# New order tables and score banks for a fused attention and expert kernel

**Profile.** The page is one execution under the profiler, slowest core; times in us unless marked ns, Lnnn a source line. Parts: engine busy times, 40 slices in busy tenths (PEclk is TensorE's granted clock), DMA queues, the critical chain, the costliest instruction groups (busy, mean ns, idle before and its releaser), DMA issues.

```text
span 1059.6 us, 18686 instructions
## 1 busy us (share of the span) xinstructions
PE 976.6 (92%) x5208; PEld 641.4 (61%) x5208; DVE 747.3 (71%) x1653; ACT 812.7 (77%) x1913; POOL 263.8 (25%) x318
## 2 busy tenths in 40 slices
PE   3798999999999999899999998999999996698996
PEld 2564467656765665566656665666566535567775
DVE  5745646875787678757875787678766788787654
ACT  3688988898899889988998799879988997233431
POOL 6002200420042004200420042004201007454663
PEclk9799999999999999999999999999999998799999
DMA  6334323432453235324532453245324259144542
GB/s 214 95 92 112 81 66 97 139 89 68 112 141 90 70 103 144 87 62 110 141 85 70 108 144 85 69 106 146 88 66 130 79 171 355 51 130 138 163 135 75
DMA packets 70884, 119.37 MB, mean 113 GB/s; under 512 B 17854, under 2 KB 18878, under 8 KB 70656
## 3 DMA queue, kind: packets, MB, share of 16 engines
q1 hardware_dynamic: 64544, 99.49, 33.9%
q0 software_dynamic: 6240, 18.68, 5.5%
HBM read 50.42 MB, written 18.66 MB: 65 GB/s over the span
## 4 chain that ended last, share of the span: by engine, by line
PE 67%; ACT 9%; issue 7%; DVE 6%; DMA 4%; SPq 3%; POOL 2%; DVEq 0%; POOLq 0%; ACTq 0%
PE jb L489 10%; PE jb L532 10%; PE jb L490 10%; PE jb L491 10%; PE hb L522 9%; PE sc L512 9%; PE sc L673 6%; ACT jb L707 5%; ACT probs L695 2%; SPq L452 2%; DVE maxima L819 1%; DVE e_lo L836 1%; PE hb L659 1%; PE jb L603 1%; DMA tiles_room<-rows,late_room 1%
## 5 line engine op out<-in xcount | busy, mean ns | idle before, releaser
L819 DVE TENSOR_REDUCE maxima<-jb 128x1 f32<-128x512 f32 x512 | 336.1, 686 | 111.2 <-PE jb L532 108.9
L707 ACT ACTIVATE jb<-jb,maxima 128x512 f32<-128x512 f32 x512 | 341.4, 676 | 42.6 <-DVE maxima L819 39.3
L695 ACT ACTIVATE probs<-sc 128x512 f32<-128x512 f32 x512 | 284.1, 605 | 38.6 <-PE sc L512 28.4
L532 PE MATMUL jb<-k_stack,q_stack 96*128 96x512 f32 x512 | 207.5, 434 | 25.3 <-ACT jb L707 10.1
L512 PE MATMUL sc<-q_stack,k_stack 98*128 98x512 f32 x512 | 182.7, 420 | 3.1 <-ACT probs L695 1.7
L532 PEld LDWEIGHTS jb<-k_stack,q_stack 96*128 96x128 f32 x512 | 95.8, 191 | 110.2 <-ACT jb L707 58.7
L522 PE MATMUL hb<-probs,values 128*32 128x512 f32 x1024 | 137.2, 609 | 0.9 <-ACT probs L695 0.7
L512 PEld LDWEIGHTS sc<-q_stack,k_stack 98*128 98x128 f32 x512 | 93.5, 189 | 68.0 <-ACT probs L695 36.1
L707 ACT ACTIVATION_READ_ACCUMULATOR jb<-jb,maxima 128x1 f32 x512 | 111.8, 218 | 0.0
L1104 POOL TENSOR_TENSOR stage<-stage,gbo 128x512 f32<-128x512 f32 x31 | 41.6, 1341 | 255.5 <-DMA stage<-in_x 255.5
L1096 POOL TENSOR_TENSOR row<-rt,tiny 128x2 f32<-128x2 f32 x15 | 12.7, 846 | 259.5 <-DVE rt L901 259.5
(11 more groups left out here) (228 smaller groups left out, 1743.7 us busy)
## 6 DMA issues: line engine op xcount, KB each, us to landing
k_stack<-k_hi SPq DMA_DIRECT2D x256, 64.0 KB, 2.0
q_stack<-q_hi SPq DMA_DIRECT2D x256, 64.0 KB, 2.0
stage<-in_x SPq DMA_DIRECT2D x63, 256.0 KB, 3.0
stage<-in_ctx_t SPq DMA_DIRECT2D x32, 256.0 KB, 3.2
k_stack<-k_lo SPq DMA_DIRECT2D x128, 64.0 KB, 2.0
q_stack<-q_lo SPq DMA_DIRECT2D x128, 64.0 KB, 2.0
e_lo<-in_ew SPq DMA_DIRECT2D x8, 1024.0 KB, 11.1
rows<-row SPq DMA_DIRECT2D x30, 257.5 KB, 3.3
```

The lines of the kernel that those rows point to most:

```text
L532: nc.tensor.matmul(jbs[j][:], q_stack[g % 2][0:MAXROW, n * P:(n + 1) * P], k_stack[g % 2][0:MAXROW, h * S:(h + 1) * S], start=True, stop=T ...
L695: nc.scalar.activation(probs[:, kt % 2, h, :], scs[(16 * g + n) % NSC][:], ACT.Exp)\
L707: nc.scalar.activation(jbs[j][:], jbs[j][:], ACT.Exp, bias=maxima[g % 2][:, n:n + 1], accum_out=row_sums[g % 2][:, n:n + 1]).then_inc(s["m ...
L819: nc.vector.tensor_reduce(maxima[g % 2][:, n:n + 1], jbs[j][:], AX.X, ALU.max, negate=True)\
```

**Starting point.**

| what | value |
|---|---|
| median of 3 runs | 1056.29 us (1055.73 to 1058.09) |
| the profiled execution | 1061.36 us, its span 1059.6 us |
| TensorE matmuls busy | 976.6 us (92%) |
| ScalarE busy | 812.7 us (77%) |
| VectorE busy | 747.3 us (71%) |
| GpSimd busy | 263.8 us (25%) |

**Reference program.**

```python
Q, K, V = query @ Wq.T + bq, key @ Wk.T + bk, value @ Wv.T + bv   # 16 heads of 32
scores = jnp.einsum('bhqd,bhkd->bhqk', Q, K) / jnp.sqrt(32)
ctx = softmax(scores) @ V
x = x + jnp.tanh(g_xattn[0]) * (ctx @ Wo.T + bo)      # query = layernorm(x), key = value = ctx_1024
...
probs = softmax(layernorm(x) @ router_w + router_b)
gate, idx = jnp.max(probs, -1), jnp.argmax(probs, -1)
x = x + jnp.tanh(g_ffn[0]) * gate[:, None] * (layernorm(x) @ expert_w[idx] + expert_b[idx])
```

**Modification.** All five engines' entries in the four order tables are laid anew, and so are the digits that pick the jb bank of each item. The set of items in each table stays the same, and so do the code of each item, the buffers and the semaphores. In places an item is moved from one side of others to the other: in the opening TensorE does K before the first transpose T4, the closing has the split LO0 after W3 and W7, and in the body TensorE's first item of a group's score pass (1S0, 2S0, 3S0, 0S0) stands some items further behind the MT of its group. The core of the diff; the rest of each table is changed in the same manner.

```diff
 ORDER = {
-        "1SQ0 1SK0 1SK1 1SQ1 ~~RW2 ~~RW3 1SQ2 1SQ3 1SK2 1SK3 ^DC0 2SQ0 2SQ1 2SK0 2SQ3 2SK2 1MD 2SQ2 2SK1 2SK3 ^DC1 ~RW0 ^DC2",
+        "1SQ3 1SQ0 1SK0 1SQ1 1SK1 ~~RW2 1SQ2 1SK2 ^DC0 1SK3 ^DC1 2SQ0 ~~RW3 2SQ1 2SK0 ^DC2 2SQ3 2SK2 1MD 2SQ2 2SK1 2SK3 ~RW1",
...
     "PE": [
-        "1M12 ~OP1 ~OPb1 1M13 V3 Vb3 ~OPc1 1M14 1M15 ~OPd1 Vc3 Vd3 2M0 ~RT0 ~RT1 0P2 1MT ~RL0 0P3 3Q 3Qb 2M1 2M2 1S0 1S1 1S2",
-        "3Qc 3Qd ~RC0 1S3 3K 3Kb 1S4 1S5 1S6 3Kc 3Kd 1S7 2M3 1S8 1P0 ~LI0 1S9 2M4 1S10 1S11 2M5 2M6 1S12 1S13 2M7 2M8 2M9",
-        "1P1 2M10 2M11 ~OP2 2M12 ~OPb2 2M13 ~OPc2 2M14 1S14 2M15 ~OPd2 ~OP3 3M0 ~OPb3 3M1 1S15 2MT ~OPc3 ~OPd3 3M2 3M3 1P2",
-        "2S0 2S1 1P3 2S2 2S3 ^T4 3M4 2S4 2S5 3M5 2S6 ~RT2 3M6 3M7 2P0 2S7 2S8 3M8 ^T5 2S9 3M9 3M10 2P1 3M11 ^T6 3M12 ^T7",
-        "2S10 2S11 3M13 3M14 ^0Q 3M15 ^0Qb ^0Qc ^0Qd ~RT3 3MT 2S12 ^0K ^0Kb 2S13 2S14 2S15 ^0Kc ^0Kd 3S0 3S1 3S2 2P2 ~RL1",
-        "2P3 3S3 3S4 3S5 ^1Q 3S6 ^0M0 3S7 ^0M1 ^0M2 3P0 3S8 ^0M3 ^1Qb ^0M4 3S9 3S10 ^0M5 ^1Qc ^0M6 3S11 3P1 ^0M7 ^0M8 3S12",
+        "~OP1 ~OPb1 1M12 1M13 1M14 ~OPc1 ~OPd1 V3 1M15 Vb3 Vc3 Vd3 ~RT0 ~RT1 0P2 2M0 1MT ~RL0 0P3 2M1 2M2 3Q 3Qb 3Qc 1S0",
+        "~RC0 1S1 1S2 3Qd 1S3 1S4 3K 3Kb 1S5 1S6 1S7 3Kc 3Kd 2M3 ~LI0 1P0 1S8 2M4 1S9 1S10 2M5 2M6 2M7 1S11 1S12 1P1 2M8",
+        "~OP2 2M9 2M10 1S13 ~OPb2 2M11 1S14 2M12 2M13 2M14 ~OPc2 2M15 ~OPd2 ~OP3 3M0 2MT 3M1 ~OPb3 1S15 3M2 3M3 ~OPc3 ~OPd3",
+        "1P2 2S0 2S1 ^T4 1P3 2S2 2S3 ~RT2 3M4 2S4 2S5 2S6 3M5 3M6 3M7 2S7 2S8 2P0 ^T5 3M8 3M9 3M10 2P1 ^T6 3M11 ^T7 3M12 2S9",
+        "2S10 2S11 3M13 3M14 ^0Q 3M15 ^0Qb ^0Qc ^0Qd ~RT3 3MT ^0K 2S12 2S13 ^0Kb ^0Kc ^0Kd 2S14 2P2 2S15 3S0 3S1 2P3 ~RL1",
+        "3S2 3S3 3S4 3S5 ^1Q 3S6 3S7 ^0M0 ^0M1 ^0M2 3P0 ^0M3 3S8 ^1Qb 3S9 ^1Qc ^0M4 3S10 3S11 ^0M5 ^0M6 3P1 3S12 ^0M7 ^1Qd",
...
 OPENING = {
-        "^DC0 ^DC1 ^DC2 LW1 LC ^DC3 ^DX0 LW0 ^DX1 ^DX2 LW2 ^DX3 ^0SK1 ^0SK0 LW3 ^0SK3 ^0SK2 ^0SQ0 ^0SQ1 ^0SQ2 ^0SQ3 ^0MD",
+        "^DC0 ^DC1 LW1 ^DC2 LC ^DC3 ^DX0 LW0 ^DX3 ^DX1 ^DX2 LW2 ^0SK1 ^0SK2 LW3 ^0SK0 ^0SK3 ^0SQ0 ^0SQ1 ^0SQ2 ^0SQ3 ^0MD",
...
     "PE": [
-        "CS ^T4 ^0K ^0Kb ^0Kc ^T5 ^0Kd ^T6 ^T7 ^0Q ^0Qb ^0Qc ^0Qd ^1Q ^1Qb ^1Qc ^1Qd ^0M0 ^0M1 ^0M2 ^0M3 ^0M4 ^0M5 ^0M6 ^0M7",
+        "CS ^0K ^0Kb ^0Kc ^0Kd ^T4 ^T5 ^T6 ^T7 ^1Q ^0Q ^0Qb ^0Qc ^0Qd ^1Qb ^1Qc ^1Qd ^0M0 ^0M1 ^0M2 ^0M3 ^0M4 ^0M5 ^0M6 ^0M7",
...
 CLOSING = {
...
     ],
     "PE": [
-        "~OP0 ~OPb0 ~OPc0 ~OPd0 ~OP2 ~OP1 ~OP3 ~OPb3 ~OPb2 ~OPb1 ~OPc1 ~OPd1 ~OPc2 ~OPc3 ~OPd2 ~OPd3 TO0 ~RT0 ~RT1 ~RT2 ~RL0",
+        "~OP2 ~OPb2 ~OPc2 ~OP0 ~OP1 ~OPb1 ~OPb0 ~OPc0 ~OPd0 ~OPc1 ~OPd1 ~OPd2 ~OP3 ~RT0 ~RT1 ~OPb3 ~OPc3 ~RT2 TO0 ~OPd3 ~RL0",
...
     "DVE": [
-        "~OP2 ~OP3 W3 LO0 W7 LO1 LO2 ~RS0 ~RG0 FI0 LO3 LO4 FI1 ~LR2 ~LR3 FI2 FI3 LO5 ~RC0 LO6 FI4 LO7 FI5 FI6 LO8 ~LI0 ~RS1",
+        "~OP2 W3 W7 LO0 ~OP3 ~RS0 LO1 ~LR2 LO2 ~RG0 FI0 LO3 FI1 ~LR3 LO4 FI2 FI3 LO5 ~RC0 LO6 FI4 ~LI0 LO7 FI5 FI6 LO8 ~RS1",
...
 BANK_TABLE = [
-    "012310231031031031201203120103210320301301",
+    "012301230230230230123023023210321032013203",
...
```

More of the change, by code:

```diff
@@ L34 @@
     "SP": [
-        "1SQ0 1SK0 1SK1 1SQ1 ~~RW2 ~~RW3 1SQ2 1SQ3 1SK2 1SK3 ^DC0 2SQ0 2SQ1 2SK0 2SQ3 2SK2 1MD 2SQ2 2SK1 2SK3 ^DC1 ~RW0 ^DC2",
-        "^DC3 ~RW1 3SK0 ~DR2 3SQ0 ~DR3 ^DX0 3SK1 ^DX1 2MD 3SQ1 ^DX2 3SQ2 ^DX3 3SK2 3SQ3 3SK3 DR0 3MD ^0SQ0 ^0SQ1 ^0SK0 ^0SK1",
-        "^0SQ2 ^0SK2 ^0SQ3 ^0SK3 ^0MD DR1",
+        "1SQ3 1SQ0 1SK0 1SQ1 1SK1 ~~RW2 1SQ2 1SK2 ^DC0 1SK3 ^DC1 2SQ0 ~~RW3 2SQ1 2SK0 ^DC2 2SQ3 2SK2 1MD 2SQ2 2SK1 2SK3 ~RW1",
+        "^DC3 ~DR2 3SK0 ~RW0 3SQ0 ~DR3 ^DX0 3SK1 ^DX1 2MD 3SQ1 ^DX2 3SQ2 ^DX3 3SK2 3SQ3 3SK3 DR0 3MD ^0SQ0 ^0SQ1 ^0SK0 ^0SK1",
+        "^0SQ2 ^0SK2 ^0SQ3 ^0SK3 DR1 ^0MD",
     ],
     "PE": [
[10 rows of a table removed]
[10 rows of a table added]
     ],
     "ACT": [
[8 rows of a table removed]
[8 rows of a table added]
     ],
     "DVE": [
[5 rows of a table removed]
[5 rows of a table added]
     ],
     "POOL": [
-        "C3 ~~OP2 ~~OP3 LX0 LX1 LX2 LX3 ~OP0 ~~LR1 ~OP1 ~LR0 ^C0 ^C1 ^C2",
+        "C3 ~~OP2 ~~OP3 LX0 LX1 LX2 LX3 ~~LR1 ~OP0 ~OP1 ~LR0 ^C0 ^C1 ^C2",
     ],
@@ L100 @@
     "SP": [
-        "1SQ1 1SK0 1SQ0 1SQ3 1SK1 ~~RW3 1SQ2 ~~RW2 ~DR2 1SK2 1SK3 ~DR3 2SQ0 2SQ1 2SK0 2SK2 2SK1 DR0 2SK3 1MD 2SQ2 2SQ3 3SK0",
-        "3SQ0 3SQ1 3SQ2 2MD 3SK1 ~RW1 ~RW0 3SQ3 3SK2 3SK3 3MD",
+        "1SQ1 1SK0 1SQ0 1SK2 ~~RW2 1SK1 1SQ3 1SQ2 1SK3 2SQ0 ~~RW3 ~DR3 2SQ2 2SK0 ~DR2 2SK1 2SK3 2SK2 2SQ1 1MD 2SQ3 3SQ0 3SQ1",
+        "DR0 3SK0 3SK1 ~RW1 2MD ~RW0 3SK3 3SQ3 3SQ2 3SK2 3MD",
     ],
     "PE": [
[6 rows of a table removed]
[6 rows of a table added]
     ],
     "ACT": [
[5 rows of a table removed]
[5 rows of a table added]
     ],
     "DVE": [
[3 rows of a table removed]
[3 rows of a table added]
     ],
     "POOL": [
-        "C3 ~~OP2 ~~OP3 LX0 LX1 LX2 LX3 ~~LR1 ~OP0 ~OP1 ~OP2 ~LR0 ~OP3",
+        "C3 ~~OP2 LX0 ~~OP3 LX1 LX2 LX3 ~~LR1 ~OP0 ~OP1 ~OP2 ~LR0 ~OP3",
     ],
@@ L130 @@
     "SP": [
-        "~DR2 W3 W0 ~~RW3 W1 W6 ~~RW2 ~DR1 ~DR3 W2 W4 W5 W7 EB ~RW0 ~RW1 ~RW3 ~RW2",
+        "~DR1 W1 W6 W0 ~~RW2 W4 ~DR2 ~~RW3 ~DR3 W7 W2 W3 W5 EB ~RW1 ~RW0 ~RW2 ~RW3",
     ],
     "PE": [
[3 rows of a table removed]
[3 rows of a table added]
         "TO25 Y24 TO26 Y25 TO27 Y26 TO28 Y27 TO29 Y28 TO30 Y29 TO31 Y30 TO32 Y31 TO33 Y32 TO34 Y33 TO35 Y34 TO36 Y35 TO37",
@@ L160 @@
 BANK_TABLE = [
-    "012310231031031031201203120103210320301301",
-    "3201321301203102310231023102031201230120310213023012012012012301201231301201202013213",
-    "21032021031031231201320132013213210021032023102310213201303210310310310321031032021023023020231031",
-    "03210203213213010320132013201301302230213231023120321302101320120120120132012013032031031030312012",
-    "01320301321321020130213021302102103310321312031230132103202130230230230213023021013012012010123023",
-    "02130102132132032012301230123023021102130103210312013021323012312312312301231230201203203202031231",
-    "23012023013013213203120312031231230023012021302103201230131203103103103120310312320321321323210310",
-    "31203231201201301321032103210310312231203230123021320312010321021021021032102103132130130131302102",
-    "10321310320320320321021302132132132121231012301230130123",
-    "012302012310230",
+    "012301230230230230123023023210321032013203",
+    "2103210230123021302130213021032102103203120312032013013013013201201200320120120102302",
+    "30210231203102313020312031231231203023012012031023102310212301201201201230130130023201021021012312",
+    "31201230213012303123102310210210231321302302310312031203101230130130130123023023312130310310301201",
+    "20130123102301232012031203103103120210231231203201320132030123023023023012312312201023203203230130",
+    "13023012031230121301320132032032013103120120132130213021323012312312312301201201130312132132123023",
+    "02312301320123010230213021321321302302310310321320132013212031231231231203103103320231321321312012",
+    "01231203210312030120132013213213201021032032013012301230131203103103103120320320012103013013013213",
+    "21301320303203023102013013013013010103120321032103210231",
+    "023122302103120",
 ]
```

**Effect.** The kernel now needs 3.2% more time.

| | median | runs | ratio to the kernel before |
|---|---|---|---|
| before, beside it | 1057.73 us | 8 (1054.87 to 1060.87) | |
| changed | 1092.21 us | 8 (1089.04 to 1094.97) | 1.0325 (95% interval 1.0305 to 1.0345) |

What follows compares the result with a forecast made beforehand. The prediction took TensorE to bound the kernel in the repeated bodies. Its terms, 8 (landings) - 3 (longer runs) + 2 (opening) - 2 (closing), summed to 5 us less: 1051.0 us, range 1040 to 1061.

Steps and rivals of the forecast that it cites:

- At most 19.6 us of open gaps can be taken out: Repeated bodies, 175 to 865 us: TensorE is busy 670.36 of 690 us, so reordering can remove at most 19.6 us.
- 8 us less from landings: Stack landings: one to three more items between a stack's last write and its first reader save 8 us of TensorE waits.
- the 3.1 us: Max-pass matmul's wait for a landing of q_lo in its stack, whole run; counted as gained, 3.1 us.
- a third of the 11.8 us: Weight loads' waits before landings of max_rows and q_lo, 60 to 860 us, mostly hidden; some 4 us counted as gained.
- knock-on waits: Further waits that follow from the landing waits; 1 us counted as gained.
- I give 3 us back for longer runs: Score and max-pass matmuls in longer runs, against three score banks, four others and a busy ScalarE: 3 us lost.
- The sentence on the strongest other side: Eight bodies: longer score-matmul runs starve VectorE and ScalarE in turn, about 1 us more each, 1064 us; slower 0.26.
- 2 us gained in the opening: Start: first K projection goes ahead of the first transposes, where TensorE waits 7.2 us for GpSimd; 2 us gained.
- 2 us lost in the closing: Closing: VectorE's first split of gathered rows, waited for 17.9 us, now stands behind both expert-weight splits; about 2 us lost.

**Why the prediction was wrong.**

The prediction was 1051 us, range 1040 to 1061, 60% for faster; measured were 1092.2 us, 3.25% slower than the kernel before.

**Main cause.** The new body order (the tables of all five engines, with its bank digits) makes each of the six full bodies 2.9 us longer (108.2 against 105.3 us, 17.5 us in all) and the first one 5.0 us, of a span that grew by 32.1 us. With the whole body table and its banks put back as before, and all the rest left new, the kernel took 1076.8 us, about 15 us less, and the full bodies fell to 105.7 us at the same granted clock of 0.99. The body order is the largest single part and not the whole: some 20 us over the kernel before remained in that run, most of it in the opening and in LAST.

How the body order costs this is shown in part. It puts other work between a stack's last landing and the first matmul that reads it, and in a stretch of each body, from the middle of group 2's max pass to the end of group 3's, ScalarE has hardly a pause (busy for 27.13 of 28.06 us in the kernel before). There the changed kernel has ScalarE wait 1.45 us in each full body for the first score matmul of group 2, and takes 29.94 us for the stretch. With one such delay put into the kernel before (the probability matmul 1P3 ahead of the score matmuls 2S0 and 2S1 on TensorE, 3ME3 behind 2E0 and 2E1 on ScalarE) it took 1068.96 against 1058.68 us, about 1 us a body. With the stretch of ten items around that place put back on TensorE and its partners on ScalarE, that wait was gone, and 0.7 us a body came back. So a delay at this place can cost time, but it is a minor part of the 2.9 us; for the rest only the whole table was undone, and its cause within the order stays open.

**"At most 19.6 us of open gaps can be taken out."** This was meant as a bound on a gain. It says nothing of what a new order can add, and the open gaps of TensorE understate its waits: with matmul records of 0.39 us at 0.23 us spacing, 10.7 of the full bodies' 17.5 us appeared as more busy time.

**"8 us less from landings" (the 3.1 us, a third of the 11.8 us, and knock-on waits).** No such gain can be seen in the time. The first half of this step happened: the weight loads' wait for max_rows went from 9.7 to 3.1 us, and the one for q_lo, 2.1 us, went away. With the old body order back, those waits returned (9.4 and 1.4 us) and the kernel was some 15 us faster. So the term of 8 us was not borne out; what the shorter waits are worth by themselves no run separates. The Trainium skill ("DMA: Bandwidth & Descriptors", Rules for kernel authors) says to issue the DMA early, compute, and wait on its semaphore late. The trace agrees that the wait shrinks by it, from 9.7 to 3.1 us. Here that did not make the kernel faster: in the one place tested in the old kernel, work put ahead of the score matmuls, with ScalarE's order moved to fit, cost 1.0%.

**"I give 3 us back for longer runs."** This is the step that failed most, by size. It was the only term for what the new body order costs: ScalarE's load of 602 in 690 us was quoted, and then the price was set at 3 us for the kernel. The body order cost 15 us by the times, and 19.7 us over seven bodies when the profiles with the new and with the old order are set side by side. The sentence on the strongest other side had it at 8 us, 1064 us. An average load of 87% was read as room everywhere, where the trace has a stretch of 28 us in which ScalarE is idle for 0.93 us. The reason that the prediction gave, longer runs of score and max-pass matmuls, is not borne out as it stands: with three runs of max-pass matmuls broken up, and one transpose put back, the kernel took 1097.49 us and no less than the changed one. The four jb banks were waited for longer (TensorE's waits for ScalarE's exponential, which frees one, rose from 10.1 to 16.3 us); by the times at which the banks came free, the best digit at each wait would have won 0.02 us a body.

**"2 us gained in the opening."** It lost 6.2 us, and the start 0.7. TensorE did K first as forecast, but VectorE's table has the K split ahead of the second tile's layer-norm statistics. It stood 3.73 us for the K projection before it took up, at 21.39 us, a tile that the kernel before had dealt with at 16.00 us. VectorE, changed kernel, then before:

```profile
20.72 0.75 DVE L844 SCALAR_TENSOR_TENSOR k_lo<-jb,bias,k_hi 128x512 fp32r<-128x512 f32 x1 [3.73 <-ACT k_hi L724]
21.39 0.68 DVE L851 BATCH_NORM_STATS2 rt<-stage 128x6 f32<-128x512 f32 x1
```

```profile
16.00 0.69 DVE L851 BATCH_NORM_STATS2 rt<-stage 128x6 f32<-128x512 f32 x1 [0.82 <-DMA stage<-in_x]
```

So the first Q matmul started at 31.72 in place of 28.14 us. The transposes' wait for GpSimd, 7.2 us before, stayed at 6.6. With the opening alone put back, the opening took 68.5 us in place of 71.8 (65.6 in the kernel before), and the whole 1090.03 us, which is within the interval of no change. The first body's 5.0 us came with the body order, not with the opening (106.7 us with the old opening, 101.6 with the old body order).

**The clock was left out.** In the opening and the first body the mean granted clock fell from 0.90 and 0.97 to 0.83 and 0.92 of full speed, where TensorE also stood idle longer (16.5 us of the opening's 71.8, against 13.7 of 65.6); the clock alternates between its levels of 2.4 and 1.2 GHz there. It is not what made the opening long: two kernels with the same new opening had 0.91 and 0.90 in it and took 73.8 us (old body order) and 71.7 us (group 2's first score matmuls moved ahead in the body), against 71.8 us at 0.83. This is the row of the second of the two:

```profile
11.90:83.60 71.70, 56.54 (x217) 37.69 (x218) 39.36 (x74) 42.20 (x97) 11.39 (x16) 0.90 0.39 109
```

For the first body, 0.08 of 106.0 us against 0.03 of 101.0 us is, as an estimate from these rows, some 5 us less of full clock; that is as much as the body lost, but it is an upper bound, as only the part in which TensorE was busy costs time. With the old body order it was 0.95 and 101.6 us, and no run separates clock from order there. The Trainium skill ("TensorE: Matmul & The Clock Gate", HAM oscillation) describes matmul bursts between long waits, which start again at the lower clock each time. In the opening the trace agrees: TensorE stood 3.99 us until 24.39 us, and the granted clock was the lower one from 23.1 to 36.8 us. In the first body it does not show this so plainly: the low spell from 111.8 us on follows waits of 0.66 us and less.

**"2 us lost in the closing."** Its sign was wrong too: 2.0 us less. The wait for VectorE's split of the gathered rows fell from 17.9 to 8.2 us, while the transposes of the last rows now waited 7.6 us. LAST, for which the sum had no term, took 4.6 us more. It has one wait of 2.06 us before the transpose 3MT, which now stands right behind 3M15, and a clock of 0.93 in place of 1.00; no run put LAST back, so what each of them costs stays open.

**What to carry to other kernels.**

Before other work is put ahead of a wait, look at who lives on what comes after it: that work can come out of the supply of an engine that has no pause of its own just then, and shorter waits in a list need not mean a shorter run. Read load by stretches and not as an average over the kernel, and line up two traces item by item; the place where the lag grows shows what a list of waits does not. In two of these runs a wait removed by itself turned up again at the next item, so test such an order by whole stretches on all engines involved, and judge by the length of a body. A cost of a new order that is named but not worked out from a stretch of the trace should get a wide range.

**What the runs showed that was not expected.**

- Waits on one chain swap names: with 2MT moved, its 0.86 us became 0.75 us before 3M2; with 2S0 moved ahead of 1P2, ScalarE's 1.45 us for the score matmul became 0.92 us for the probability matmul. Both kernels were no faster (ratios 1.0341 and 1.0350 against 1.0325).
- Two items moved, one on each of two engines, at one place of the body cost 1.0% (1.0103, 1.0070 to 1.0136), in a kernel of 1,889 TensorE items.
- TensorE's busy time rose by 21.3 us with the same 5208 matmuls, half of it (10.7 us) in the full bodies, where the granted clock was 1.00 before and 0.99 now; at the same 0.99 with the old body order the full bodies were busy 9.1 us less.
- The same new opening took 71.8 us at a mean granted clock of 0.83 and 71.7 us at 0.90.
